# First image through the empty ring, two buffer sets for the last groups, and a held upper half in the last image

**Profile.** How to read it: one execution, slowest core, us unless ns; L and a number is a source line. 1 busy time by engine, 2 the same in 40 slices (tenths; PEclk the granted TensorE clock), 3 DMA queues, 4 the chain that set the end, 5 groups by cost and what they waited for, 6 DMA issues and landing times.

```text
span 4862.7 us, 141670 instructions
## 1 busy us (share of the span) xinstructions
PE 4446.0 (91%) x51792; PEld 4264.2 (88%) x51792; DVE 3599.0 (74%) x7894; ACT 3328.0 (68%) x8843; POOL 3219.9 (66%) x3519
## 2 busy tenths in 40 slices
PE   1888999999999999999999999999999999999950
PEld 1788899999999999999999999999999999999940
DVE  3766788887887778787888778887887867777740
ACT  4666677777777777776777777777777766666621
POOL 1455566677777777776777777777777767777640
PEclk9999999999999999999999999999999999999985
DMA  5444455576877777777877767787777766666548
GB/s 169 112 102 111 112 123 127 134 187 163 188 190 184 178 176 186 185 188 164 186 190 187 182 166 189 184 187 171 183 189 183 182 142 155 158 152 157 123 123 202
DMA packets 1852770, 798.84 MB, mean 164 GB/s; under 512 B 1663008, under 2 KB 1663408, under 8 KB 1852080
## 3 DMA queue, kind: packets, MB, share of 16 engines
q1 hardware_dynamic: 1852080, 789.77, 67.7%
HBM read 395.15 MB, written 260.05 MB: 135 GB/s over the span
## 4 chain that ended last, share of the span: by engine, by line
PE 69%; POOL 13%; issue 6%; POOLq 3%; DMA 3%; ACT 2%; SPq 2%; DVE 1%; ACTq 0%; DVEq 0%
PE bank L1040 47%; PE bank L1201 7%; PE bank L1145 6%; PE bank L1188 4%; POOL xl L644 3%; PE bank L1175 3%; POOL dl L655 2%; POOL vals L651 2%; DMA chunk<-x 2%; POOL vpart L598 2%; POOL fin L604 2%; SPq L355 1%; DMA out<-fin 1%; ACT xh L793 1%; ACT ysq L784 1%
## 5 line engine op out<-in xcount | busy, mean ns | idle before, releaser
L644 POOL TENSOR_TENSOR xl<-xr,xh 128x512 fp32r<-128x512 f32 x512 | 654.5, 1278 | 584.0 <-ACT xh L793 569.5
L651 POOL TENSOR_TENSOR vals<-vals,vpart 128x528 f32<-128x528 f32 x512 | 614.8, 1201 | 519.1 <-ACT vpart L829 518.8
L943 DVE TENSOR_TENSOR gath<-bank,mv 128x512 f32<-128x512 f32 x512 | 353.9, 691 | 642.7 <-PE bank L1145 641.7
L931 DVE TENSOR_REDUCE rank<-bank 128x8 f32<-128x512 f32 x1024 | 694.1, 689 | 94.2 <-PE bank L1040 81.4
L655 POOL TENSOR_TENSOR dl<-dsq,dh 128x512 fp32r<-128x512 f32 x512 | 661.1, 1291 | 53.9 <-ACT dsq L831 53.7
L768 ACT ACTIVATE yh<-bank,bpf 128x256 fp32r<-128x256 f32 x1024 | 428.7, 469 | 364.2 <-PE bank L1040 363.3
L1040 PE MATMUL bank<-xh,wph 128*128 128x256 f32 x2048 | 583.4, 285 | 93.1 <-POOL xl L644 60.0
L803 ACT ACTIVATE dh<-bank 128x512 fp32r<-128x512 f32 x512 | 305.2, 596 | 525.4 <-PE bank L1175 525.1
L952 DVE TENSOR_TENSOR hot<-bank,rank 128x512 bf16<-128x512 f32 x1024 | 654.9, 681 | 0.0
L598 POOL TENSOR_TENSOR vpart<-vals,vpart 128x528 bf16<-128x528 f32 x512 | 611.4, 1194 | 64.0 <-ACT vpart L762 63.9
L1040 PE MATMUL bank<-ch,yh 128*128 128x256 f32 x2048 | 621.0, 303 | 0.0
(11 more groups left out here) (169 smaller groups left out, 13183.3 us busy)
## 6 DMA issues: line engine op xcount, KB each, us to landing
chunk<-x SPq DMA_DIRECT2D x512, 256.0 KB, 3.8
xr<-x SPq DMA_DIRECT2D x1024, 128.0 KB, 2.5
mixed<-xr SPq DMA_DIRECT2D x480, 256.0 KB, 2.6
fin<-mixed SPq DMA_DIRECT2D x480, 256.0 KB, 3.7
out<-fin SPq DMA_DIRECT2D x960, 128.0 KB, 3.3
hot_t<-hot SPq DMA_TRANSPOSE x1024, 2.5
out<-xr SPq DMA_DIRECT2D x64, 128.0 KB, 2.8
wraw<-wp_t SPq DMA_DIRECT2D x1, 512.0 KB, 4.0
```

The costliest lines, as they stand in the source:

```text
L644: pool.tensor_tensor(xl[:, G0 % 2], xr[:, G0 % SLOTS], xh[:, G0 % 2].bitcast(F32), ALU.subtract).then_inc(s_xl, 1)
L651: pool.tensor_tensor(vals[:, G2 % 2], vals[:, G2 % 2], vpart[:, 0], ALU.subtract).then_inc(s_r1, 1)
L931: op = V.tensor_reduce(rank[:, t], sims[t], axis=AX.X, op=ALU.max)
L943: V.tensor_tensor(gath[:, :].rearrange("p (a c) -> p a c", c=CH), g_ps[:, :].rearrange("p (a c) -> p a c", c=CH), mv[:, J1 % SIGS].rearran ...
```

**Starting point.**

- median of 3 runs: 4877.42 us (4873.61 to 4877.58)
- profiled execution: 4864.42 us, its span 4862.7 us
- mean granted PE clock: 0.973
- busy: PE, DVE, ACT, POOL: 4446.0, 3599.0, 3328.0, 3219.9 us
- DMA: 798.84 MB, mean 164 GB/s

**Reference program.**

```
# layer 0, on x normalised over groups of 8 channels of an image
y = einsum('nchw,dc->ndhw', gn(x), Wp) + bp          # 512 channels: 8 heads of 32 point + 32 value
# in each of 2x2 regions of 64x64 pixels and each head: 64 centres, means over strided 8x8 samples
sim   = sigmoid(alpha * cos(point, centre point) + beta)
mv, i = max and argmax of sim over the centres        # one centre for each pixel
agg   = (centre value + sum of mv*value over its pixels) / (1 + sum of mv)
disp  = mv * agg[i]
x     = x + Wm @ disp + bm
# layer 1: a gate for each channel, from the same group statistics of the new x
s     = sigmoid(relu(mean over all cosine filters of gn(x) @ w1.T) @ w2.T)
out   = x + gn(x) * s
```

**Patch.** Three edits, in SP's, ACT's, DVE's, POOL's and PE's lists.

1. The 64 chunks of image 0 use 12 slots of the ring that are still empty (slots 4 to 15) in place of the 4 chunk buffers; a refill waits for the square 12 chunks back. The next image's first four chunks and x group 4 follow as before, the latter with a wait for the last square.
2. From group 494 on (`late`) the gathered, weighted and split rows alternate between two sets of buffers; the second consists of buffers that the front of the pipeline no longer needs (vals, ysq, half of xh and xl, bank 1). For these groups projection and addition come one step later (`lagged`), and the loop has one step more. The gate of the last image starts a step later.
3. The upper 16 bands of the last image are loaded during steps 506 to 533 (14 of them) and after the loop (2) into buffers that have become free, as whole rows (`hold`, 4 DMAs a band in 256-byte pieces), scaled there, and stored with one DMA of 512 KB a band in 2 KB rows. The lower 16 bands are scaled from the ring into the same buffers once the upper band there has been stored. The loads through `fin` of the last image are gone.

```diff
+FIRST = 12
-    STEPS = NG + ADD + 8
+    STEPS = NG + ADD + 9
+        start = [PER * n + PER + ADD - 1 + (n == N - 1) for n in range(N)]
+        return [(n, i - start[n]) for n in range(N) if 0 <= i - start[n] < 7]
...
+        def chunk_buffer(u):
+            if u < UNITS:
+                return xr[:, AHEAD + u % FIRST].rearrange("p k f -> p (k f)")
+            return chunk[:, u % CHUNKS]
...
+        hold = [hot_t[:, 2 * h:2 * h + 2].rearrange("p a k f -> p (a k f)").bitcast(F32) for h in range(HOTS // 2)]
+        hold += [chunk[:, 2 * h:2 * h + 2].rearrange("p a f -> p (a f)") for h in range(2)]
+        hold += [w[:, :, :].rearrange("p k f -> p (k f)") for w in (wraw, ws)]
+        hold += [pool4[:, :, :, :].rearrange("p k a b -> p (k a b)")]
+        hold += [fin[:, q].rearrange("p f k c -> p (f k c)") for q in range(2)]
...
+        def held_at(i):
+            found = [h for h in range(HOTS // 2) if i == max(last_in(2 * h), last_in(2 * h + 1)) + GATHER + 1]
+            for h, at in ((9, NG - 6), (10, NG - 6), (11, NG - 4), (12, NG - 2), (13, NG - 1)):
+                if i == at:
+                    found.append(h)
+            return found
+        late = NG - 18
+        def before(J):
+            return J - 1 if J <= late else J - 2
+        def lagged(i, lag):
+            return i - lag if i - lag < late else i - lag - 1 if i - lag - 1 >= late else -1
+        second = [vals[:, 0].rearrange("p t h c -> p (t h c)")[:, 0:TILES * HEADS * CH], ysq, xh[:, 0], xl[:, 0], bank[1]]
+        sets = [(gath, dsq, dh, dl, bank[6]), second]
...
             def load_chunk(u):
-                sp.wait_ge(s_squared, upto(u - CHUNKS))
-                sp.dma_start(chunk[:, u % CHUNKS], xb[n, :, k, b * ROWS * W:(b + 1) * ROWS * W]
-                             ).then_inc(s_chunk[u % CHUNKS], 16)
+                if n == 0:
+                    sp.wait_ge(s_squared, upto(u - FIRST))
+                elif u - CHUNKS >= UNITS:
+                    sp.wait_ge(s_squared, upto(u - CHUNKS))
+                sp.dma_start(chunk_buffer(u), xb[n, :, k, b * ROWS * W:(b + 1) * ROWS * W]
+                             ).then_inc(chunk_signal(u)[0], 16)
...
+            def hold_band(h):
+                if h < HOTS // 2:
+                    sp.wait_ge(s_g, upto(max(last_in(2 * h), last_in(2 * h + 1))))
...
+                else:
+                    sp.wait_ge(s_out[h - 14], upto((N - 1) * BANDS // 2 - 1, 16 * 2 * K))
+                for f, G in enumerate(band_groups(N - 1, h)):
+                    sp.wait_ge(s_tmp[G % 4], upto(G // 4, 16))
+                    for k in range(K):
+                        sp.dma_start(hold[h][:, k, :, f], tmp[G, :, k * PX:(k + 1) * PX].rearrange(
+                            "p (r c) -> p r c", c=RW)).then_inc(s_held[h], 16)
...
             n, half = N - 1, BANDS // 2
-            for j in range(2):
-                load_band(n * BANDS + half + j, n, j, n * BANDS - 2 + j)
+            for h in (half - 2, half - 1):
+                hold_band(h)
             for j in range(BANDS):
-                q = n * BANDS + j
-                for s in s_last:
-                    sp.wait_ge(s, upto(j))
-                if j < half:
-                    store_band(q, n, half + j, [xr[:, j], xr[:, j + GROUPS]])
-                else:
-                    store_band(q, n, j - half, [fin[:, q % 2, f] for f in range(2)])
-                    if j + 2 < BANDS:
-                        load_band(q + 2, n, j + 2 - half, q)
+                for told in s_last:
+                    sp.wait_ge(told, upto(j))
+                sp.dma_start(ob[n, :, :, j * ROWS * W:(j + 1) * ROWS * W],
+                             hold[j % half].rearrange("p k r f c -> p k (r f c)")).then_inc(s_gone[j % half], 16)
...
                 if on(J1):
                     pool.wait_ge(s_dh, upto(J1))
-                    pool.wait_ge(s_o, upto(J1 - 1))
+                    pool.wait_ge(s_o, upto(before(J1)))
...
+                h = j % (BANDS // 2)
+                into = hold[h][:, 0].rearrange("p r f c -> p f r c")
+                if j == h:
+                    act.wait_ge(s_held[h], 16 * 2 * K)
+                    band = into
                 else:
-                    act.wait_ge(s_fin[q % 2], upto(n * BANDS // 2 + (j - BANDS // 2) // 2, 32))
+                    act.wait_ge(s_gone[h], 16)
+                    band = xr[:, h:h + GROUPS + 1:GROUPS, 0].rearrange("p f (r c) -> p f r c", c=RW)
...
                 if on(J1):
                     pe.wait_ge(s_te[J1 % 4], upto(J1 // 4, 16 * TILES))
-                    pe.wait_ge(s_dh, upto(J1 - 1))
+                    pe.wait_ge(s_dh, upto(before(J1)))
+                    weighted, g_bank = weighted_set(J1)[0], weighted_set(J1)[4]
```

More of the change, by code:

```diff
@@ L356, in store_band @@
                                      halves[f][:, k].rearrange("p (r c) -> p r c", c=RW)).then_inc(s_out[q % 2], 16)
-            for u in range(CHUNKS):
+            for u in range(FIRST):
                 load_chunk(u)
@@ L361, in _ @@
                 load_x(G)
-            for u in range(CHUNKS, min(N * UNITS, UNITS + CHUNKS)):
+            for u in range(FIRST, min(N * UNITS, UNITS + CHUNKS)):
                 load_chunk(u)
@@ L800, in _ @@
                     act.wait_ge(s_dt, upto(J1))
[L801 to L803 removed]
+                    act.wait_ge(s_o, upto(before(J1)))
+                    act.wait_ge(s_dl, upto(before(J1)))
+                    if J1 == late + 1:
+                        act.wait_ge(s_v, upto(NG - 1))
+                        act.wait_ge(s_n2, upto(NG - 1))
+                        act.wait_ge(s_xl, upto(NG - 1))
+                    _, d_all, d_high, _, d_bank = weighted_set(J1)
+                    nc.scalar.activation(d_high[:, :, :], d_bank[:, :].rearrange("p (m f) -> p m f", m=M), ACT.Copy)
                 for n, link in fold_at(i):
@@ L830, in _ @@
                 if on(J1):
-                    nc.scalar.activation(dsq[:, :, :], d_ps, ACT.Copy).then_inc(s_dh, 1)
+                    nc.scalar.activation(d_all[:, :, :], d_bank[:, :].rearrange("p (m f) -> p m f", m=M), ACT.Copy
+                                         ).then_inc(s_dh, 1)
                 for n, c in units_at(i - 1):
@@ L893, in pool_chunk @@
                     dve.wait_ge(s_pl, upto(n - 1))
-                dve.wait_ge(s_chunk[u % CHUNKS], upto(u // CHUNKS, 16))
-                V.tensor_reduce(pool4[:, k, b], chunk[:, u % CHUNKS].rearrange("p (r b c) -> p b r c", b=BLOCKS, c=CS),
+                loaded, count = chunk_signal(u)
+                dve.wait_ge(loaded, count)
+                V.tensor_reduce(pool4[:, k, b], chunk_buffer(u).rearrange("p (r b c) -> p b r c", b=BLOCKS, c=CS),
                                 axis=AX.XY, op=ALU.add).then_inc(s_pooled, 1)
@@ L1020, in _ @@
             for j in range(BANDS):
-                q = n * BANDS + j
-                if j < BANDS // 2:
-                    band = xr[:, j:j + GROUPS + 1:GROUPS, 1]
-                else:
-                    dve.wait_ge(s_fin[q % 2], upto(n * BANDS // 2 + (j - BANDS // 2) // 2, 32))
-                    band = fin[:, q % 2, :, 1]
-                V.tensor_scalar(band, band, scale[b2][:, 1:2], offset[b2][:, 1:2], ALU.mult,
+                h = j % (BANDS // 2)
+                into = hold[h][:, 1].rearrange("p r f c -> p f r c")
+                if j == h:
+                    dve.wait_ge(s_held[h], 16 * 2 * K)
+                    band = into
+                else:
+                    dve.wait_ge(s_gone[h], 16)
+                    band = xr[:, h:h + GROUPS + 1:GROUPS, 1].rearrange("p f (r c) -> p f r c", c=RW)
+                V.tensor_scalar(into, band, scale[b2][:, 1:2], offset[b2][:, 1:2], ALU.mult,
                                 ALU.add).then_inc(s_last[1], 1)
```

73 lines of the change are left out of this document (51 added, 22 removed).

**Effect.** The edit saved 2.5% of the run time.

The changed kernel takes 4756.91 us (median of 4 runs, 4749.32 to 4765.19), the kernel before 4877.5 beside it (4873.61 to 4885.52). The ratio is 0.9751, 95% interval 0.973 to 0.9772. The profiled execution took 4749.32 us with a span of 4747.4, which is 115.3 less than the 4862.7 of before. The forecast was 4769.

A forecast was written before the change was run, and what follows sets the result against it. PE, busy 40.00 of 40 us, was taken to bound the full steps, with the change acting at both ends. Gains of 18.7 + 21.6 + 68.5 = 108.8 us off the median 4877.4 gave 4769 us, range 4750 to 4800.

The forecast's parts named there:

- First chunks: First pass over image 0: twelve queued chunk loads at 341 GB/s end it at 63.7 instead of 82.36 us, gaining 18.7.
- the 60 to 69 named as a sign: First pass: the last square at 60 to 69 us in the profile after would show the forecast right.
- The fold: Weight folding after the first pass: moves up whole, with no gain of its own counted.
- Drain: After the last x group: eight rounds of 7.6 instead of 10.04 us give 19.5, an earlier start 2.1; 21.6 us gained.
- not evenly 3.4 to 4.2 as expected: Drain: gathers 3.4 to 4.2 us apart in the profile after would show the forecast right.
- Held loads in the steps, and the gate: Steps 506 to 511 and gate chain: counted 0; range 0 to 4 us for the loads, 0 or 1.5 for the gate.
- Tail: Last image's stores: held upper half stored in 2 KB rows at 341 GB/s, 56.9 instead of 125.4 us, gaining 68.5.
- (1): Rival, drain: gains nothing because SP's round grows to 10.04 us with held bands; time 4790; chance 0.12.
- (2): Rival, tail: whole rows stored no faster than 213.5 GB/s, 29.4 us more, time 4798; chance 0.11.
- (3): Rival, first pass: chunk loads stay at 243 GB/s despite the ring; time 4787; chance 0.04.
- (4): Rival, tail: 32 stores to the same memory part slow down; at 95 GB/s the time is 4896; chance 0.03.
- the estimate by 207 in the prediction: Tail: at the skill page's 207 GB/s the stores would take about 81 us and the time be about 4801.

The follow-up runs named there:

- the run with half the work: Changed kernel, only the first 256 of 512 elements of each image 0 chunk pooled and squared; last square ends at 58.75 us instead of 59.71.
- the held loads first: Changed kernel with each held band's four loads issued before the wait for the band store's landing; 4740.04 us, again 4739.38 us.
- the early ones: Changed kernel with held loads ahead of the landing wait and the last two held bands loaded in the drain's last rounds; 4735.52 us, again 4734.84.
- held loads beside one set: Kernel before with only the third edit (held upper half, whole-row stores, one buffer set); 4794.08 us, ratio 0.9841.
- two sets alone: Kernel before with only the second edit (two buffer sets from group 494 on, no held bands); 4832.69 us, ratio 0.992.
- the run with pieces: Changed kernel with each of the last 32 stores split into four DMAs of 256-byte pieces; 4785.65 us, ratio 0.9832.

**Why the prediction held, and where it was off.**

- **The sum.** 108.8 us were forecast and the stages show 115.3 (medians: 120.6). All three gains came at the places given. The median is 12 us under the forecast, and 6.5 of it the stages show: one rate, put too low twice, brought some 9.7 more than forecast and the fold 1.9, while the drain brought 4.1 less and the steps 0.9. So it is in part luck, by misses that cancel, that the sum came so near. The rest is within what the runs of one kernel spread.
- **First chunks: 22.65 instead of 18.7.** The term that was mis-sized is the rate: 341 GB/s was taken as the middle between 312 and 371, since "nothing speaks for one end"; it came to 377 with a queue twelve deep, above both bounds, and the last square at 59.71 us, just ahead of the 60 to 69 named as a sign. With 377 the forecast's own sum gives about 59 us. The upper bound was the better guide: the microseconds of the earlier trace rows had a share of 1.00 to 1.08, so they showed the DMA engines full, whereas 243/0.78 divides by a share that with four buffers never was the limit. That ACT and DVE stay hidden was right, but with hardly 0.01 us a chunk to spare; the run with half the work shows that they hide.
- **The fold: 1.9 that was not forecast, and is not the change's.** The 32 fold matmuls took 426 ns in the profile of before and 277 in that of after:

```profile
L1075 PE MATMUL bank<-ws,pl 128*64 128x128 f32 x32 | 3.7, 426 | 0.9 <-ACT cen L709 0.9
```

```profile
L1171 PE MATMUL bank<-ws,pl 128*64 128x128 f32 x32 | 2.0, 277 | 0.9 <-ACT cen L790 0.9
```

  The value does not go with an edit, nor with the kernel: with the held loads first the two profiles have 277 and 424, with the early ones 426 and 277. It goes with TensorE's clock, of which the traces keep records. In the profile of after the first record is full clock (2.4 GHz) from 75.3 us on, and the 32 matmuls run from 76.5 to 78.6, inside it. In that of before the first record begins at 103.1 us, when the 32 (99.35 to 103.09) are over. The six profiles with 277 ns all have their first record before the 32 begin; in the eight with 414 to 426 it begins in their last microsecond or later. Where no record has begun yet the stage view prints a clock of 1.00, and so it hides this. That the 32 ran at the lower level (1.2 GHz) in those eight is my reading. It fits the first steps: in the profile of after a matmul of 256 columns takes 0.41 us at a granted clock of 0.50 (93 to 106 us) and 0.28 at 0.99 (106 to 108). PE had worked on the fold, with gaps, since 67.5 us in the one profile and 90.1 in the other; why the clock rises earlier in some executions is not shown.
- **Drain: 17.5 instead of 21.6.** The start was right: the first store comes 11.8 us after POOL's `csq` instead of 13.7, 1.9 gained (forecast 2.1). The last four rounds gained 0.7 (forecast 0). The mis-sized term is the round, 8.18 us instead of 7.6, inside the bounds 6.74 and 8.3. Its parts over the eight rounds: store issues 2.62 us (taken as 2.11), landing wait 2.34 (2.31), load 0.88 (0.81), held loads 2.06 (2.1), and 0.3 for gaps and a wait for POOL. So the landing was right, and the store's four issues take longer than in the drain before (3.61 us at 4632.32). Held loads alone do not do it, nor are they needed for it: with held loads beside one set the four issues took 2.14 us, with two sets alone 2.54. What lengthens them stays open. That PE follows SP was right for the second half of the drain. When nothing holds it up the PE step is 2.6 us (gathers at 4637.66 and 4640.24), not 3.05, which the sum did not use; so gathers come 2.6 us apart or, behind a wait for dl, 4.9 and more (4632.80 to 4637.66), and not evenly 3.4 to 4.2 as expected.
- **Held loads in the steps, and the gate: 0, as forecast.** The steps differ by 0.9 us between the two profiles, far inside the 13.7 by which that stretch varies. That the held loads cost nothing there was not measured any finer.
- **Tail: 74.2 instead of 68.5.** Again the rate. With 381 in place of 341 the forecast's own sum (6.5 + 44.0 + 1.2) gives 51.7 us; 51.2 were measured.
- **The rivals.** (1) A drain without gain: the rounds are 8.18, not 10.04, so it did not happen, but its mechanism is the one that took 14.6 of 32.0 us, and it acts through SP's order and the landing wait. (2) Stores at 213.5 GB/s: 381 measured; the run with pieces shows 215 to the same places, so the pieces are the old limit. (3) First chunks at 243: 377. (4) Stores that slow each other down: not seen. The two halves of a store lie 8 MiB apart and its partitions 64 KiB, and it runs as fast as the loads (381 GB/s against 377). The Trainium skill's rule in "DMA: Bandwidth & Descriptors", section "Latency and other measured facts", on copies whose partitions lie a large power of two apart, does not show at this spacing. The page's pitches run from partition to partition and begin at 512 KiB, where its 207 GB/s is close to the 214 that it calls full; only from 2 MiB on are its copies clearly slow. So the estimate by 207 in the prediction was not one of a loss by spacing.
- **What I had not priced** is the order of the held loads in SP's list. The forecast named the wait for the landing and the held loads as links of one queue, but did not ask whether one can pass during the other. That order is worth 10 us and more. It is most of what the held loads cost: with two sets alone the drain is 85.32 us, with the held loads first 89.56 and 87.29.

**What to carry to other kernels.**

In a queue that issues and waits in order, put issues that wait for nothing ahead of the wait for a landing, not behind it; when a transfer is added to a loop, look first for such a wait to hide it in. A rate for a full queue is read from stretches whose DMA share is 1, not from a less busy stretch scaled up, and how deep the queue must be is found by trying two depths, since a buffer's time grows with the depth. Cut spans into stages at common events before comparing kernels: the drain of this one repeats to within some 3 us and its tail to within 0.3, while a stretch that no edit touches varies by 14. When a loop of several engines is slow, add up the list of the engine that issues, waits included: here it accounted for the round where the busy shares of PE and the DMA engines did not.

**What the runs showed of the chip that I had not expected.**

- 2 KB rows run at 377 to 387 GB/s, read or written alike, with the DMA share at 1.04 to 1.06; 256-byte pieces at 215.
- Four stores of 128 KB in 256-byte pieces take SP 2.11 us to issue in the drain before, and 2.4 to 2.9 on average, up to 3.9, in the drains with two sets, with or without held loads. With a full queue in the tail four of them take 2.4 (21.70 us for 36 in the run with pieces). What lengthens the issue is not shown.
- The same 32 fold matmuls take 277 ns each in some executions and 414 to 426 in others, as TensorE's clock has risen before them or not.
